# Attention scores from two 256-column products per head, with the two parts of q stacked on the rows

## The chip, the cores and the metric

The kernel runs on one core of one Trainium2 chip. The metric is device time in microseconds (us) of one execution. The engines are TensorE (PE, with its weight loads shown as PEld), VectorE (DVE), ScalarE (ACT), GpSimd (POOL) and SyncE (SP, which issues DMAs). Each works through its own instructions in program order and waits for the others at semaphores.

## The reference

Two residual layers on x of 32 x 192 x 64 x 64. The first normalises in groups, projects to q, k and v, adds 5x5 depthwise convolutions, and attends inside windows of 64 x 4 pixels; the second convolves each channel with a generated 55x55 filter. The part that matters here:

```python
SCALE = (DIM // NUM_HEADS) ** (-0.5)          # DIM 192, 4 heads of 48
q = im2cswin(conv2d(q, w_q5, b_q5, pad=2, groups=DIM) + cape)
k = im2cswin(conv2d(k, w_k5, b_k5, pad=2, groups=DIM) + cape)
vw = im2cswin(v)                              # windows of 64 x 4: 256 tokens
q = q * SCALE
attn = jnp.einsum('whqd,whkd->whqk', q, k)
attn = jax.nn.softmax(attn, axis=-1)
out = jnp.einsum('whqk,whkd->whqd', attn, vw)
```

There are 512 windows (32 images of 16), each with 256 tokens and 4 heads.

## The kernel before

The phases follow one another: filter, projection, depthwise convolutions, attention, statistics, long convolution. The change is in `attention_phase` alone, which takes one window after another. A window's tokens are two blocks of 128; its heads are two pairs, and a head takes 64 rows of the array (48 and padding), so a pair fills 128 rows. `own(e)` (L796) is the half of the rows of head e: 0 to 63 or 64 to 127.

fp32 accuracy of the scores comes from splitting: `turn` (L937) transposes q and k of a window on TensorE into the PSUM tile `ps_t`; ScalarE rounds them into the upper parts `q_hi` and `kz_hi` (`upper_q` L1039, `upper_k` L1044), and VectorE writes what is left into `q_lo` and `kz_lo` (`lower_q` L1109, `lower_k` L1115). `kz_hi` and `kz_lo` have one stretch of 256 keys for each head of a pair, with zeros on the rows of the other head, so that one product over 128 rows and 512 columns gives the scores of both heads. `score` (L949) makes three of them for each unit u of a window (a pair of heads times a block of 128 queries, so four units): upper q with upper k, lower q with upper k, upper q with lower k.

For a unit, `rowmax` (L1104) on VectorE takes the negated maximum of each row out of `ps_s`, `exps` (L1062) on ScalarE makes the two exponentials, `turn_probs` (L964) on TensorE transposes them, VectorE and ScalarE in turn copy them to SBUF (`take_probs`), `weigh` (L973) multiplies by v, ScalarE takes the result to SBUF (`take_out`, L1055), `turn_back` (L990) transposes it again, and `scale` (L1126) on VectorE divides by the sums. `statistics` (L1137) adds 5 or 6 statistics instructions on VectorE in 12 of an image's 16 windows.

The order on each engine is written out by hand: `window` of TensorE (L1000), `window` of ScalarE (L1069) and `image` of VectorE (L1147). `ps_s` and `ps_p` have two buffers and `ps_t` has one. So `turn` of window n+2 waits until `lower_k` of window n+1 has read `ps_t`. On TensorE it stands behind the `turn_back` that waits for ScalarE's `take_out`, and ahead of the first score of window n+1:

```python
if u == 1:
    if not first:
        turn_back(n - 1, 1)
    if ahead >= 2:
        turn(n + 2, p)
```

The semaphores `turned_hi` and `turned_lo` count the upper and the lower parts: three each for a window.

Of the kernel before, what the change touches and what calls it, by code (L numbers as in the profile page):

```python
# [740 lines left out]
def attention_phase(nc, a, qkv, qkc, x1, stats):  # L741
# [5 lines left out]
    with ExitStack() as ctx:  # L747
# [12 lines left out]

        q_hi = [sb(f"c_q_hi{i}", [P, 2 * TOKENS], F32R) for i in range(2)]
        q_lo = [sb(f"c_q_lo{i}", [P, 2 * TOKENS], F32R) for i in range(2)]
        kz_hi = [sb(f"c_kz_hi{i}", [P, 2, 2, TOKENS], F32R) for i in range(2)]
        kz_lo = [sb(f"c_kz_lo{i}", [P, 2, 2, TOKENS], F32R) for i in range(2)]
        prob = sb("c_prob", [P, 4, 2, TOKENS])
# [83 lines left out]
        @block.gpsimd  # L851
        def _(pool):
            for p in range(2):
                pool.memset(qk[p][:, :, :, :], 0.0).then_inc(cleared, 1)
                pool.memset(vs[p][:, :, :, :], 1.0).then_inc(cleared, 1)
                pool.memset(kz_hi[p][:, :, :, :].bitcast(F32), 0.0).then_inc(cleared, 1)
                pool.memset(kz_lo[p][:, :, :, :].bitcast(F32), 0.0).then_inc(cleared, 1)
                pool.sem_inc(x1_stored[p], 16)
                pool.sem_inc(st_stored[p], 16)
            pool.sem_inc(x1_made, 2)  # L860
            pool.wait_ge(cleared, 8)


            def stage_qk(i, w):
                h, p = w // HW, w % 2
                if w % HW == 0:
                    pool.wait_ge(qk_landed[h], i * 32 + 32)
                if not (isinstance(i, int) and i * 16 + w < 2):
                    pool.wait_ge(turned, i * 16 + (w - 1))
                pool.sem_inc(passed, 1)  # L870
                for s in range(2):
                    dst = qk[p][:, s, :, :].rearrange("p b (h d) -> p b h d", h=HEADS)[:, :, :, 0:HD]
                    m = pool.tensor_copy(dst, pair(rqk[h][:, s, :], w % HW))
                m.then_inc(qk_staged, 1)

            def stage_v(i, w):
                h, p = w // HW, w % 2
                if w % HW == 0:
                    pool.wait_ge(v_landed[h], i * 32 + 32)
                if not (isinstance(i, int) and i * 16 + w < 2):  # L880
                    pool.wait_ge(pv, i * 32 + 2 * w)
                pool.sem_inc(passed, 1)
                pool.tensor_copy(vs[p][:, :, :, 0:HD], pair(rv[h][:, :], w % HW)).then_inc(v_staged, 1)

            def sum_cx(i, w):

                h = w // HW
                if w % HW == 0:
                    pool.wait_ge(cx_landed[h], i * 32 + 32)
                pool.tensor_tensor(pair(rcx[h][:, 0, :], w % HW), pair(rcx[h][:, 0, :], w % HW),  # L890
                                   pair(rcx[h][:, 1, :], w % HW), ALU.add).then_inc(cx_summed, 1)

            def finish(i, w):

                h = w // HW
                if w % HW == 0:
                    pool.wait_ge(x1_stored[h], i * 16 + 16)
                    if not (isinstance(i, int) and i == 0):
                        pool.wait_ge(bn_done, i * 2 + (h - 1))
                pool.wait_ge(scaled, i * 16 + (w + 3))  # L900
                pool.wait_ge(cx_summed, i * 16 + (w + 1))
                pool.tensor_tensor(pair(x1t[h][:, :], w % HW),  # L902
                                   attn[w % 2][:, :].rearrange("p (b h d) -> p b h d", b=2, h=HEADS),
                                   pair(rcx[h][:, 0, :], w % HW), ALU.add).then_inc(x1_made, 1)

            def image(i, first, last):
                for w in range(2 * HW):
                    if w + 2 < 2 * HW:
                        stage_qk(i, w + 2)
                    elif not last:  # L910
                        stage_qk(i + 1, w + 2 - 2 * HW)
                    if w + 1 < 2 * HW:
                        stage_v(i, w + 1)
                        sum_cx(i, w + 1)
                    elif not last:
                        stage_v(i + 1, 0)
                        sum_cx(i + 1, 0)
                    if w:
                        finish(i, w - 1)
                    elif not first:  # L920
                        finish(i - 1, 2 * HW - 1)

            stage_qk(0, 0)
            stage_qk(0, 1)
            stage_v(0, 0)
            sum_cx(0, 0)
            image(0, True, False)
            with pool.Fori(1, IMAGES - 1) as i:
                image(i, False, False)
            image(IMAGES - 1, False, True)  # L930
            finish(IMAGES - 1, 2 * HW - 1)

        @block.tensor
        def _(pe):


            def turn(n, p):  # L937

                pe.wait_ge(qk_staged, n + 1)
                if not (isinstance(n, int) and n == 0):  # L940
                    pe.wait_ge(turned_lo, n * 3)
                for s in range(2):
                    for two in range(2):
                        for b in range(2):
# [4 lines left out]
            def score(n, u, p):  # L949

                two, b = u // 2, u % 2
                if u == 0:
                    pe.wait_ge(turned_lo, n * 3 + 3)
                if not (isinstance(n, int) and n * 4 + u < 2):
                    pe.wait_ge(expd, n * 8 + 2 * (u - 1))
                out = ps_s[:, u % 2, :]
                queries = slice(two * TOKENS + b * P, two * TOKENS + (b + 1) * P)
                keys = lambda t: t[p][:, two, :, :].rearrange("p e t -> p (e t)")
                pe.matmul(out, q_hi[p][:, queries], keys(kz_hi), start=True, stop=False)
                pe.matmul(out, q_lo[p][:, queries], keys(kz_hi), start=False, stop=False)  # L960
                m = pe.matmul(out, q_hi[p][:, queries], keys(kz_lo), start=False, stop=True)  # L961
                m.then_inc(scores, 1)

            def turn_probs(n, u):  # L964
# [73 lines left out]
        def _(act):  # L1038
            def upper_q(n, p):  # L1039

                act.wait_ge(turned, n + 1)
                act.activation(q_hi[p][:, :], ps_t[:, 0, :], ACT.Copy, scale=SCALE).then_inc(turned_hi, 1)

            def upper_k(n, p, e):  # L1044
                act.activation(kz_hi[p][own(e), :, e, :], ps_t[own(e), 1, :].rearrange("p (a t) -> p a t", a=2),
                               ACT.Copy).then_inc(turned_hi, 1)

            def take_probs(n, h):
# [54 lines left out]
        def _(dve):  # L1103
# [4 lines left out]

            def lower_q(n, p):  # L1109

                dve.wait_ge(turned_hi, n * 3 + 1)
                dve.scalar_tensor_tensor(q_lo[p][:, :], ps_t[:, 0, :], SCALE, q_hi[p][:, :].bitcast(F32),
                                         ALU.mult, ALU.subtract).then_inc(turned_lo, 1)

            def lower_k(n, p, e):  # L1115
                dve.wait_ge(turned_hi, n * 3 + (2 + e))
                dve.tensor_tensor(kz_lo[p][own(e), :, e, :], ps_t[own(e), 1, :].rearrange("p (a t) -> p a t", a=2),
                                  kz_hi[p][own(e), :, e, :].bitcast(F32), ALU.subtract).then_inc(turned_lo, 1)

# [456 lines left out]
```

## Time and profile before

| | us |
|---|---|
| median of 3 runs | 13784.93 (13774.96 to 13785.68) |
| the profiled execution, its own time | 13782.02 |
| span of its instructions | 13780.3 |
| busy: PE | 13293.6 (96%) |
| busy: DVE | 11159.9 (81%) |
| busy: ACT | 8256.3 (60%) |
| busy: POOL | 4977.2 (36%) |

Busy is the time in which an engine had at least one instruction of the program in work; matmuls are pipelined and their ends are modelled, so overlapping matmuls make TensorE look fuller than its array is. The attention phase lies from about 4580 to 8966 us of the span. A row of a timeline has the start and the length of an instruction (or of several of one kind, merged, with their count), and in brackets the idle time ahead of it with what ended that.

### The profile page before, as it was taken

The numbers are of one execution on the slowest core, as the hardware profiler recorded it, in microseconds if no ns is written. First come the engines' busy times: TensorE is split into PE (matmuls) and PEld (weight loads), VectorE is DVE, ScalarE is ACT, GpSimd is POOL, SyncE is SP. The second block draws the span as 40 slices with busy tenths as digits, with TensorE's granted clock in tenths as the row PEclk, the third lists the DMA queues.
The fourth block names the chain that finished last, engine by engine and source line by source line (L and its number), as shares of the span: only waits on it lengthen the run. The fifth ranks groups of instructions, "written<-read, shape, count | busy, mean of one in ns | idle before, by whom it ended". The sixth has DMA issues, their size and how long they took to land. (4 is left out here: it accounts for less than half of the span.)

```text
span 13780.3 us, 232173 instructions
## 1 busy us (share of the span) xinstructions
PE 13293.6 (96%) x75776; PEld 11022.1 (80%) x75776; DVE 11159.9 (81%) x14321; ACT 8256.3 (60%) x10990; POOL 4977.2 (36%) x4380
## 2 busy tenths in 40 slices
PE   6999989999999899999999999969999999999999
PEld 5999967777777677777777777759999999999999
DVE  5666656666666688888888888879999999999999
ACT  4777733333333577777777777735555555555555
POOL 1111122222222466666666666623333333333332
PEclk9999999999999999999999999989999999999999
DMA  5999888888887555555555555444444444544443
GB/s 157 256 255 257 243 264 262 261 261 260 261 261 254 143 141 140 142 139 142 141 140 138 140 139 139 116 116 126 127 129 114 127 126 127 129 115 127 126 127 90
DMA packets 1788987, 2327.31 MB, mean 169 GB/s; under 512 B 43522, under 2 KB 1544898, under 8 KB 1739074
## 3 DMA queue, kind: packets, MB, share of 16 engines
q1 hardware_dynamic: 1702658, 1839.83, 44.5%
q0 software_dynamic: 86016, 484.84, 15.9%
q14 instruction: 302, 2.47, 0.1%
q8 instruction: 11, 0.18, 0.0%
HBM read 1507.09 MB, written 817.40 MB: 169 GB/s over the span
## 5 line engine op out<-in xcount | busy, mean ns | idle before, releaser
L77 PE MATMUL e_ps<-e_xh,e_th 128*128 128x480 f32 (+7 forms) x8640 | 2947.7, 341 | 70.1 <-DVE e_xl L1459 69.7
L79 PE MATMUL e_ps<-e_xh,e_tl 128*128 128x480 f32 (+7 forms) x8640 | 2955.2, 342 | 0.0
L78 PE MATMUL e_ps<-e_xl,e_th 128*128 128x480 f32 (+7 forms) x8640 | 2948.3, 341 | 0.0
L1106 DVE TENSOR_REDUCE c_nmax<-c_ps_s 128x2 f32<-128x512 f32 x2048 | 1407.0, 687 | 764.5 <-PE c_ps_s L961 710.8
L1066 ACT ACTIVATE c_prob<-c_ps_s,c_nmax 128x256 f32<-128x256 f32 x4096 | 1717.6, 472 | 407.8 <-DVE c_nmax L1106 380.9
L1397 POOL TENSOR_TENSOR e_g<-e_t 128x3777 f32<-128x3777 f32 x192 | 1246.1, 6490 | 1433.4 <-DVE e_xl L1459 1410.4
L77 PEld LDWEIGHTS e_ps<-e_xh,e_th 128*128 128x128 f32 x8640 | 1621.7, 188 | 158.3 <-DVE e_xl L1459 73.9
L78 PEld LDWEIGHTS e_ps<-e_xl,e_th 128*128 128x128 f32 x8640 | 1623.9, 188 | 86.7
L79 PEld LDWEIGHTS e_ps<-e_xh,e_tl 128*128 128x128 f32 x8640 | 1622.4, 188 | 80.6
L1429 ACT ACTIVATE e_th<-e_g 128x1920 fp32r<-128x1920 f32 x384 | 1581.5, 4118 | 7.3 <-PE e_ps L79 3.7
L674 ACT ACTIVATE b_th<-b_t 128x384 fp32r<-128x384 f32 x576 | 522.7, 907 | 1716.5 <-PE b_ps L79 1675.0
L77 PE MATMUL b_ps<-b_xh,b_th 128*128 128x512 f32 x3456 | 1484.9, 430 | 50.7 <-DVE b_xl L689 50.7
L1456 DVE TENSOR_TENSOR e_tl<-e_g,e_th 128x1920 fp32r<-128x1920 f32 x384 | 1521.6, 3962 | 9.2 <-ACT e_th L1429 5.1
L79 PE MATMUL b_ps<-b_xh,b_tl 128*128 128x512 f32 x3456 | 1491.7, 432 | 0.0
L78 PE MATMUL b_ps<-b_xl,b_th 128*128 128x512 f32 x3456 | 1488.1, 431 | 0.0
L654 POOL DMA_DIRECT2D b_t<-in_w x1152 | 595.1, 517 | 2142.7 <-DVE b_tl L686 2040.0
L969 PEld LDWEIGHTS c_ps_p<-c_ident,c_prob 128*128 128x128 f32 x8192 | 1018.1, 140 | 282.6 <-issue 0.8
L969 PE MATMUL c_ps_p<-c_ident,c_prob 128*128 128x128 f32 x8192 | 1225.7, 272 | 0.0
L1429 ACT ACTIVATE e_th<-e_t 128x1920 fp32r<-128x1920 f32 x192 | 783.4, 4080 | 721.6 <-PE e_ps L79 669.0
L467 ACT ACTIVATE a_tok<-a_ps 128x576 f32<-128x576 f32 x832 | 956.5, 1191 | 398.4 <-PE a_ps L525 374.2
L902 POOL TENSOR_TENSOR c_x1t<-c_attn,c_rcx 128x384 f32<-128x384 f32 x512 | 624.1, 1219 | 1431.3 <-DVE c_attn L1133 1425.9
L985 PE MATMUL c_ps_w<-c_probT,c_v 128*64 128x256 f32 x8192 | 1110.0, 392 | 0.6 <-issue 0.3
(151 smaller groups left out, 27677.7 us busy)
## 6 DMA issues: line engine op xcount, KB each, us to landing
e_t<-kpad POOLq DMA_DIRECT2D x384, 944.8 KB, 10.6
b_t<-in_w POOLq DMA_DIRECT2D x1152, 96.0 KB, 5.8
q<-a_tok SPq DMA_DIRECT2D x32, 3072.0 KB, 17.0
k<-a_tok SPq DMA_DIRECT2D x64, 1536.0 KB, 10.1
v<-a_tok SPq DMA_DIRECT2D x32, 3072.0 KB, 20.0
b_raw_v<-v SPq DMA_DIRECT2D x24, 4096.0 KB, 29.3
b_raw_q<-q SPq DMA_DIRECT2D x24, 4096.0 KB, 17.6
b_raw_k<-k SPq DMA_DIRECT2D x24, 4096.0 KB, 31.8
```

The costliest lines, as they stand in the source:

```text
L77: pe.matmul(out, w_hi, x_hi, start=start, stop=False)
L78: pe.matmul(out, w_hi, x_lo, start=False, stop=False)
L79: return pe.matmul(out, w_lo, x_hi, start=False, stop=stop)
L467: act.activation(place(k), product(k), ACT.Copy).then_inc(prod_free[slot(k)], 1)
L902: pool.tensor_tensor(pair(x1t[h][:, :], w % HW), attn[w % 2][:, :].rearrange("p (b h d) -> p b h d", b=2, h=HEADS), pair(rcx[h][:, 0, :], ...
L969: m = pe.transpose(ps_p[:, u % 2, e * TOKENS + kb * P:e * TOKENS + (kb + 1) * P], prob[:, u, e, kb * P:(kb + 1) * P], ident[:, :])
L985: m = pe.matmul(ps_w[HP * e:HP * (e + 1), 0:TOKENS], vs[p][:, kb, 2 * two + e, :], probT[two][:, e, kb, :, :].rearrange("p b t -> p (b t)" ...
L1066: act.activation(prob[:, h, b, :], ps_s[:, h % 2, b * TOKENS:(b + 1) * TOKENS], ACT.Exp, bias=nmax[:, h, b:b + 1]).then_inc(expd, 1)
L1106: dve.tensor_reduce(nmax[:, h, :], ps_s[:, h % 2, :].rearrange("p (b t) -> p b t", b=2), AX.X, ALU.max, negate=True).then_inc(maxed, 1)
L1397: pool.tensor_tensor(g[:, :], t[p][:, 0:TL55 - PW], t[p][:, PW:TL55], ALU.subtract).then_inc(g_made, 1)
L1429: act.activation(taps(th[s][:, :]), matrices(p, s), ACT.Copy).then_inc(hi, 1)
L1456: dve.tensor_tensor(taps(tl[s][:, :]), matrices(j % 2, s), taps(th[s][:, :].bitcast(F32)), ALU.subtract).then_inc(lo, 1)
```

## The change

`q_hi` and `q_lo` become one tile `qs[p]` of [128, 2, 512]: for head e of a pair, the rows `own(e)` hold the upper part of q and the other 64 rows, which were multiplied by zeros before, hold its lower part. `kz_hi` holds the upper part of k on both halves of the rows, so that one product of 256 columns gives upper and lower q with upper k; `kz_lo` keeps its zeros, and a second product of 256 columns gives upper q with lower k. A unit's scores then come from four products of 256 columns where there were three of 512.

For this, ScalarE writes upper q in two instructions of 64 rows (one of 128 before) and upper k in four of 64 rows (two before), and VectorE writes lower q in two of 64 rows (one of 128 before). The counts of the semaphores follow: 6 upper and 4 lower parts for a window. `lower_q` waits for the upper part of its head; `lower_k` of head e waits until both writes of upper k of that head are done. The two zero fills of `kz_hi` are gone.

```diff
-        q_hi = [sb(f"c_q_hi{i}", [P, 2 * TOKENS], F32R) for i in range(2)]
-        q_lo = [sb(f"c_q_lo{i}", [P, 2 * TOKENS], F32R) for i in range(2)]
+        qs = [sb(f"c_qs{i}", [P, 2, 2 * TOKENS], F32R) for i in range(2)]
...
-                pool.memset(kz_hi[p][:, :, :, :].bitcast(F32), 0.0).then_inc(cleared, 1)
...
-                    pe.wait_ge(turned_lo, n * 3)
+                    pe.wait_ge(turned_lo, n * 4)
...
-                    pe.wait_ge(turned_lo, n * 3 + 3)
+                    pe.wait_ge(turned_lo, n * 4 + 4)
...
-                out = ps_s[:, u % 2, :]
                 queries = slice(two * TOKENS + b * P, two * TOKENS + (b + 1) * P)
-                keys = lambda t: t[p][:, two, :, :].rearrange("p e t -> p (e t)")
-                pe.matmul(out, q_hi[p][:, queries], keys(kz_hi), start=True, stop=False)
-                pe.matmul(out, q_lo[p][:, queries], keys(kz_hi), start=False, stop=False)
-                m = pe.matmul(out, q_hi[p][:, queries], keys(kz_lo), start=False, stop=True)
+                for e in range(2):
+                    out = ps_s[:, u % 2, e * TOKENS:(e + 1) * TOKENS]
+                    pe.matmul(out, qs[p][:, e, queries], kz_hi[p][:, two, e, :], start=True, stop=False)
+                    m = pe.matmul(out, qs[p][:, e, queries], kz_lo[p][:, two, e, :], start=False, stop=True)
...
-                act.activation(q_hi[p][:, :], ps_t[:, 0, :], ACT.Copy, scale=SCALE).then_inc(turned_hi, 1)
+                for e in range(2):
+                    act.activation(qs[p][own(e), e, :], ps_t[own(e), 0, :], ACT.Copy, scale=SCALE).then_inc(turned_hi, 1)
...
             def upper_k(n, p, e):
                 act.activation(kz_hi[p][own(e), :, e, :], ps_t[own(e), 1, :].rearrange("p (a t) -> p a t", a=2),
                                ACT.Copy).then_inc(turned_hi, 1)
+                act.activation(kz_hi[p][own(1 - e), :, e, :], ps_t[own(e), 1, :].rearrange("p (a t) -> p a t", a=2),
+                               ACT.Copy).then_inc(turned_hi, 1)
...
-                dve.wait_ge(turned_hi, n * 3 + 1)
-                dve.scalar_tensor_tensor(q_lo[p][:, :], ps_t[:, 0, :], SCALE, q_hi[p][:, :].bitcast(F32),
-                                         ALU.mult, ALU.subtract).then_inc(turned_lo, 1)
+                for e in range(2):
+                    dve.wait_ge(turned_hi, n * 6 + (1 + e))
+                    dve.scalar_tensor_tensor(qs[p][own(1 - e), e, :], ps_t[own(e), 0, :], SCALE,
+                                             qs[p][own(e), e, :].bitcast(F32), ALU.mult, ALU.subtract).then_inc(turned_lo, 1)
...
-                dve.wait_ge(turned_hi, n * 3 + (2 + e))
+                dve.wait_ge(turned_hi, n * 6 + (4 + 2 * e))
```

ScalarE's order in one window before, from the exponentials of unit 1 on (`c_kz_hi` is upper k, `c_prob` the exponentials, `c_outT` the taken result, `c_probT` the copied probabilities, `c_q_hi` upper q):

```order
L1045 ACTIVATE c_kz_hi<-c_ps_t 64x2x256
L1066 ACTIVATE c_prob<-c_ps_s,c_nmax 128x256 x2
L1060 ACTIVATE c_outT<-c_ps_w 128x256
L1052 ACTIVATE c_probT<-c_ps_p 128x4x128
L1066 ACTIVATE c_prob<-c_ps_s,c_nmax 128x256 x2
L1042 ACTIVATE c_q_hi<-c_ps_t 128x512
L1066 ACTIVATE c_prob<-c_ps_s,c_nmax 128x256 x2
L1045 ACTIVATE c_kz_hi<-c_ps_t 64x2x256
L1060 ACTIVATE c_outT<-c_ps_w 128x256
```

and the same stretch of ScalarE with the change (`c_qs` is the stacked q):

```order
L1044 ACTIVATE c_kz_hi<-c_ps_t 64x2x256
L1046 ACTIVATE c_kz_hi<-c_ps_t 64x2x256
L1067 ACTIVATE c_prob<-c_ps_s,c_nmax 128x256 x2
L1061 ACTIVATE c_outT<-c_ps_w 128x256
L1053 ACTIVATE c_probT<-c_ps_p 128x4x128
L1067 ACTIVATE c_prob<-c_ps_s,c_nmax 128x256 x2
L1041 ACTIVATE c_qs<-c_ps_t 64x512 x2
L1067 ACTIVATE c_prob<-c_ps_s,c_nmax 128x256 x2
L1044 ACTIVATE c_kz_hi<-c_ps_t 64x2x256
L1046 ACTIVATE c_kz_hi<-c_ps_t 64x2x256
L1061 ACTIVATE c_outT<-c_ps_w 128x256
```

Nothing changes places; each write of upper k (L1046 behind L1044) and of upper q has a second one behind it, and one of those stands ahead of the exponentials and the `take_out` of each half of the window.

VectorE's order in one window before, from the reciprocals of `scale` on (`c_attn` is the divided result, `c_q_lo` lower q, `c_nmax` a row maximum, `c_kz_lo` lower k):

```order
L1130 RECIPROCAL c_rden<-c_ps_o 128x8
L1133 TENSOR_TENSOR c_attn<-c_ps_o,c_rden 128x384
L1112 SCALAR_TENSOR_TENSOR c_q_lo<-c_ps_t,c_q_hi 128x512
L1106 TENSOR_REDUCE c_nmax<-c_ps_s 128x2 x2
L1123 COPY c_probT<-c_ps_p 128x4x128
L1117 TENSOR_TENSOR c_kz_lo<-c_ps_t,c_kz_hi 64x2x256 x2
```

and with the change:

```order
L1132 RECIPROCAL c_rden<-c_ps_o 128x8
L1135 TENSOR_TENSOR c_attn<-c_ps_o,c_rden 128x384
L1114 SCALAR_TENSOR_TENSOR c_qs<-c_ps_t,c_qs 64x512 x2
L1107 TENSOR_REDUCE c_nmax<-c_ps_s 128x2 x2
L1125 COPY c_probT<-c_ps_p 128x4x128
L1119 TENSOR_TENSOR c_kz_lo<-c_ps_t,c_kz_hi 64x2x256 x2
```

One instruction of 128 rows for lower q has become two of 64 rows, in the same place ahead of the next row maximum.

## Rows read from the trace of the kernel before

**Rows 1.** Windows: stretch, its us, busy PE PEld DVE ACT POOL, clock, DMA share, GB/s

```profile
8980.00:9040.00 60.00, 5.64 (x7) 2.03 (x8) 31.18 (x19) 1.28 (x1) 0.20 (x1) 0.53 0.28 109
4700.00:8900.00 4200.00, 4167.73 (x27513) 3024.74 (x27512) 3445.09 (x7371) 3190.73 (x7369) 2550.54 (x2456) 1.00 0.54 139
```

**Rows 2.** The view of tile c_ps_s: its row maximum (count, min/median/max ns, first and last start)

```profile
L1106 DVE TENSOR_REDUCE c_nmax<-c_ps_s x2048: 670/691/694, 4585.4 to 8964.4; 128x2 f32<-128x512 f32 x187
```

**Rows 3.** The waits, 5000 to 8900 us: total us, times, longest us

```profile
DVE c_nmax L1106 <- issue: 36.5, 28, 1.5
```

**Rows 4.** The timeline of DVE, one window of the attention: start us, us, instruction

```profile
7010.60 0.69 DVE L1106 TENSOR_REDUCE c_nmax<-c_ps_s 128x2 f32<-128x512 f32 x1 [1.24 <-PE c_ps_s L961]
...
7012.04 0.56 DVE L1133 TENSOR_TENSOR c_attn<-c_ps_o,c_rden 128x384 f32<-128x384 f32 x1
7012.51 0.68 DVE L1112 SCALAR_TENSOR_TENSOR c_q_lo<-c_ps_t,c_q_hi 128x512 fp32r<-128x512 f32 x1
7013.11 0.68 DVE L1106 TENSOR_REDUCE c_nmax<-c_ps_s 128x2 f32<-128x512 f32 x1
7013.71 0.89 DVE L1143 BATCH_NORM_STATS2 c_st<-c_x1t 128x6 f32<-128x96 f32 x5
7014.51 0.68 DVE L1106 TENSOR_REDUCE c_nmax<-c_ps_s 128x2 f32<-128x512 f32 x1
...
7015.70 1.40 DVE L1117 TENSOR_TENSOR c_kz_lo<-c_ps_t,c_kz_hi 64x512 fp32r<-64x512 f32 x2
7017.13 0.69 DVE L1106 TENSOR_REDUCE c_nmax<-c_ps_s 128x2 f32<-128x512 f32 x1
7018.98 0.69 DVE L1106 TENSOR_REDUCE c_nmax<-c_ps_s 128x2 f32<-128x512 f32 x1 [1.16 <-PE c_ps_s L961]
```

**Rows 5.** The timeline of PE at the end of that window

```profile
7017.15 1.09 PE L945 MATMUL c_ps_t<-c_ident,c_qk 128*128 128x128 f32 x8
7018.00 0.48 PE L959 MATMUL c_ps_s<-c_kz_hi,c_q_hi 128*128 128x512 f32 x1
7018.32 0.39 PE L960 MATMUL c_ps_s<-c_kz_hi,c_q_lo 128*128 128x512 f32 x1
7018.55 0.39 PE L961 MATMUL c_ps_s<-c_kz_lo,c_q_hi 128*128 128x512 f32 x1
```

**Rows 6.** The view of tile c_ps_t: the splits into upper and lower part

```profile
L1045 ACT ACTIVATE c_kz_hi<-c_ps_t x1024: 577/588/598, 4579.9 to 8954.9; 64x512 fp32r<-64x512 f32 x171
...
L1042 ACT ACTIVATE c_q_hi<-c_ps_t x512: 597/598/600, 4579.4 to 8950.4; 128x512 fp32r<-128x512 f32 x171
L1112 DVE SCALAR_TENSOR_TENSOR c_q_lo<-c_ps_t,c_q_hi x512: 678/680/693, 4580.0 to 8952.7; 128x512 fp32r<-128x512 f32 x171
```

**Rows 7.** The timeline of ACT, the same window

```profile
7012.05 0.58 ACT L1045 ACTIVATE c_kz_hi<-c_ps_t 64x512 fp32r<-64x512 f32 x1
7012.53 0.37 ACT L1060 ACTIVATE c_outT<-c_ps_w 128x256 f32<-128x256 f32 x1
...
7013.87 0.83 ACT L1066 ACTIVATE c_prob<-c_ps_s,c_nmax 128x256 f32<-128x256 f32 x2
7014.73 0.59 ACT L1045 ACTIVATE c_kz_hi<-c_ps_t 64x512 fp32r<-64x512 f32 x1
7015.35 0.84 ACT L1066 ACTIVATE c_prob<-c_ps_s,c_nmax 128x256 f32<-128x256 f32 x2
7016.08 0.39 ACT L1060 ACTIVATE c_outT<-c_ps_w 128x256 f32<-128x256 f32 x1
```

**Rows 8.** The timeline of PE in the long convolution, products of 288 columns

```profile
10003.37 0.29 PE L77 MATMUL e_ps<-e_xh,e_th 128*128 128x288 f32 x1
10003.50 0.29 PE L78 MATMUL e_ps<-e_xl,e_th 128*128 128x288 f32 x1
```

**Rows 9.** POOL by line in the attention phase: busy us, mean ns, idle before

```profile
L873 POOL COPY c_qk<-c_rqk 128x384 f32<-128x384 f32 x1024 | 839.4, 856 | 13.3 <-DMA c_rqk<-k_conv 13.3
...
L856 POOL MEMSET c_kz_hi<- 128x1024 f32 x1 | 0.9, 942 | 0.0
```

More of the change, by code:

```diff
@@ L860, in _ @@
             pool.sem_inc(x1_made, 2)
-            pool.wait_ge(cleared, 8)
+            pool.wait_ge(cleared, 6)
             def stage_qk(i, w):
```

## The prediction

> **What bounds the kernel now.** The change touches the attention phase alone, so I first look at how that phase runs. The windows view shows for 4200 us of it PE busy 4167.73 us, DVE 3445.09, ACT 3190.73, at a granted clock of 1.00 [rows 1]. That invites the reading that TensorE is the bound. But matmul records overlap, so I look next at how a window repeats. The row maximum runs 2048 times, four to a window, from 4585.4 to 8964.4 us [rows 2]: 4379.0 / 511.75 = **8.56 us a window**. In that time DVE is busy 0.82 x 8.56 = 7.02 us and ACT 0.76 x 8.56 = 6.50 us.
>
> What takes 8.56 us? The timeline of VectorE shows one real wait, at the row maximum of unit 0 of the next window: 1.24 and 1.16 us, for the third score product [rows 4]. Followed back from there, the work closes in a loop that I call the **vector loop**. From `rowmax` of unit 0 to `lower_q`: 7010.60 to 7012.51, 1.91 us. `lower_q` to `rowmax` of unit 1: 0.60. From there past five statistics to `rowmax` of unit 2: 1.40 (0.80 of it the statistics, 7013.71 to 7014.51). To `lower_k`: 1.19. Both `lower_k`: 1.40, to 7017.10 [rows 4]. Then TensorE starts `turn`, at 7017.15, 0.05 later: it had waited for `ps_t`. It takes 0.85 until the first score product at 7018.00; the third starts at 7018.55 and ends 0.39 later, and 0.04 after that comes the next `rowmax`, at 7018.98 [rows 4, 5]. That is 0.98 from the first product. Sum: 1.91 + 0.60 + 1.40 + 1.19 + 1.40 + 0.05 + 0.85 + 0.98 = 8.38 us. Besides, once an image (28 times) VectorE waits 36.5 / 28 = 1.3 us for its own issue [rows 3], or 0.08 a window. So 8.46 of 8.56 us are explained. TensorE is part of this loop for under 2 us; most of it is VectorE's own order.
>
> **The change, part by part.**
>
> *Score products.* The 288-column products of the long convolution start 0.13 us apart [rows 8], those of 512 columns 0.23 [rows 5]. A straight line through both gives 0.12 for 256 columns; the ends I allow are 0.11 (eight 128-column transposes with their weight loads take 0.85, so 0.106 each [rows 5]) and 0.13. The first spacing is 0.09 longer than the others, 0.32 against 0.23 [rows 5]. So the fourth product starts 0.21 + 0.12 + 0.12 = 0.45 us after the first, lasts some 0.28 (the 288-column one 0.29 [rows 8]), and with the 0.04 the row maximum starts 0.77 after the first product, not 0.98: **0.21 saved for each unit**, 0.84 a window on TensorE. Only one unit's score lies in the loop; the rest becomes idle time.
>
> *Lower q.* An instruction on 64 rows takes as long as one on 128: upper k 588 ns, upper q 598 [rows 6]. So each half of lower q takes 0.68 us. What matters is whether neighbours overlap. `lower_q` starts 0.47 behind `scale`'s 0.56 us division, and `rowmax` 0.60 behind it: each start lies some 0.1 us ahead of the other's end [rows 4]. The two `lower_k`, on rows 0 to 63 and then 64 to 127, take 1.40 together, and the row maximum starts at 7017.13, 0.03 behind their end [rows 4]: no overlap where the half of the rows changes. Lower q now reads one half and writes the other. I take no overlap at any of its three borders: 0.12 more ahead of it (0.56 + 0.03 against 0.47), and 2 x 0.71 = 1.42 against 0.60 for it. So **0.94 more on VectorE**, all in the vector loop; the low end, with overlap at all three, is 0.60.
>
> The Trainium skill (VectorE: DVE Perf Modes, section "Two Vector instructions with no wait between them") speaks against the change here: an instruction is held until all earlier ones have finished when an input starts in another group of 32 rows than the last read of the same memory, or its output in another than the last write. The `lower_k` rows agree, though read and write change together there. By that rule all three borders are held, and the loops come out as summed here; with overlap they would be 0.34 shorter.
>
> *Upper q and k.* ScalarE gets three more instructions of 64 rows, 0.59 us each [rows 6], 1.77 a window, so 6.50 becomes some 8.3 us. Where overlap holds, `take_out` follows 0.48 behind upper k of rows 0 to 63; behind upper k of rows 64 to 127 (0.59) the exponentials start 0.62 later, without overlap [rows 7]. I take 0.62 for the second copy of that one; the low end is 0.48.
>
> *The loop that now closes through ScalarE.* `rowmax` of unit 1 to its exponentials 0.69 + 0.03 = 0.72; exponentials to upper k 0.86 (7013.87 to 7014.73); upper k 0.62; exponentials of unit 2 to `take_out` 0.73; `take_out` 0.39 and 0.03 to hand over [rows 7]. TensorE's `turn_back` is two transposes, 0.22; then `turn` 0.85, score 0.98 [rows 5]; `rowmax` of unit 0 to `lower_q` 1.91; `lower_q` 0.60 to `rowmax` of unit 1 [rows 4]. Before: 0.72 + 0.86 + 0.62 + 0.73 + 0.42 + 0.22 + 0.85 + 0.98 + 1.91 + 0.60 = 7.91, hidden behind the 8.38 of the vector loop. With the change: + 0.62 (second copy of upper k) - 0.21 + 0.12 + 0.82 = **9.26 us**. This is the **scalar loop**.
>
> *The vector loop with the change.* 8.38 - 0.21 + 0.94 = 9.11 in windows with five statistics groups, 9.27 with six (0.16 more), and 9.11 - 0.80 = 8.31 with none.
>
> *The rest.* Upper q twice and upper k of rows 0 to 63 twice lie in ScalarE's waits ahead of later exponentials, and TensorE's waits for the new counts are those of the same instructions. Two zero fills of 0.94 us go; POOL's first copies wait 13.3 us for their DMA anyway [rows 9], so they cost nothing, or 1.9 us if that cover were gone. The second copies in the two windows ahead of the steady order cost once, some 3 us. No DMA changes.
>
> *The sum.* The longer loop sets the window: 9.26, with 0.08 for the image's end 9.34. Against 8.56 that is +0.78 us, times 512 windows **+399 us**. The profiled execution took 13782.0 us (span 13780.3), 3 us under the median of 13784.9. So 14181, say **14180 us**. What is late next: `take_out`, and behind it `turn_back` and `turn`; TensorE then idles near 1 us at `turn_back`.
>
> **The rivals.**
>
> *The vector loop alone binds* (0.17): the copies on ScalarE cost no time of their own. For it: ScalarE's rows show overlap behind one of the two upper k. The Trainium skill (ScalarE: Activation LUTs, section "What ACT_TABLE_LOAD costs") says that back-to-back instructions overlap by some 93 ns; by that alone upper k would take 0.49 twice, which the rows of rows 64 to 127 do not show. Then 12 of 16 windows have 9.16 on average and four 8.31: 8.95 + 0.08 = 9.03, + 0.47 x 512 = +241, so 14023.
>
> *Everything overlaps* (0.06): 0.34 less for lower q and 0.14 less for the copy leave 8.78 in the scalar loop and 8.77 in the vector loop: + 0.30 x 512 = +154 us, 13936.
>
> *Faster, because TensorE was the bound* (0.05): if the scores' columns set the window and the engines could slide against each other, the fullest engine would decide, ScalarE with 8.3 us: - 0.26 x 512 = -133 us, 13649. It decides if the second half of lower q adds under 0.3 us to the vector loop, so that this stays under 8.56 less 0.08; with every overlap it adds 0.60. For it speaks PE's 99%; against it `turn`, 0.05 us behind `lower_k`, and the wait of 1.2 us for unit 0's score.
>
> *The change doesn't bring cheaper scores* (0.04): if 256 columns took the 0.23 of 512, the fourth product would start 0.78 after the first, and the row maximum 1.21: 0.44 more, 9.78 with the image's end, + 1.22 x 512 = +625, 14407. The line through 288 and 512 columns speaks against it.
>
> *TensorE's clock falls* (0.03): after the phase, where PE is busy 5.64 of 60 us, the granted clock is 0.53, near 1.2 GHz of 2.4; inside it is 1.00 [rows 1]. If the new idle times brought the lower level, `turn_back`, `turn` and score in the scalar loop, 1.84 us, would double: about 15120. The idle pieces stay near 1 us, so I think it unlikely.
>
> *Both sides cancel* (0.02): within 28 us, 0.2% of the time, which is about what a measurement of this kernel can tell from no change.
>
> **How the numbers follow.** My forecast has 0.63, and its own range is 14140 (0.08 less a window, from the spacings and handovers) to 14300 (0.23 more: the 0.10 that the vector loop before doesn't explain, 0.03 if the products start 0.13 apart, and 0.10 if the two loops, 9.26 and up to 9.27, bind in turn). The range for 8 in 10 reaches down to the vector loop alone: 14010 to 14300; outside it lie 0.06 + 0.05 + 0.04 + 0.03 + 0.02 = 0.20. Faster 0.05, within 0.2% 0.02, slower 0.93.
>
> **What would show it.** Right: a window of 9.2 to 9.4 us; score products 0.12 apart; the two halves of lower q about 1.4 us together, and the next row maximum behind their end; each upper k of rows 64 to 127 with a copy of 0.59 us not overlapping; `turn_back` of TensorE waiting for `c_outT` by nearly 1 us a window; PE well under 99% in the phase at clock 1.00. Wrong: if TensorE's `turn` still waits for `lower_k` in most windows, the scalar loop isn't the one; if halves overlap, 13936; if the window stays under 8.6, VectorE and ScalarE had slack that these loops don't show.

## The result and the profile after

The changed kernel takes 14241.67 us (median of 4, 14235.91 to 14246.07) where the kernel before took 13785.31 on the same chip: a ratio of 1.0333, with a 95% interval of 1.0315 to 1.035, or 456 us slower. The forecast was 14180 us in a range of 14010 to 14300.

The first lines of the page after, and its windows view of the same 4200 us of attention as in [rows 1] (busy us of PE, PEld, DVE, ACT, POOL, then the granted clock):

```profile
span 14234.2 us, 238795 instructions
...
PE 13038.3 (92%) x77824; PEld 10938.2 (77%) x77824; DVE 11649.6 (82%) x14833; ACT 9209.5 (65%) x12526; POOL 4949.6 (35%) x4378
```

```profile
4700.00:8900.00 4200.00, 3546.32 (x26589) 2657.89 (x26586) 3528.32 (x7094) 3703.05 (x7976) 2277.54 (x2216) 0.99 0.49 125
```

TensorE has fallen from 4167.73 us to 3546.32, ScalarE has risen from 3190.73 to 3703.05, VectorE from 3445.09 to 3528.32, in a stretch that holds fewer windows now. No engine is full any more: it is waits that set the time. The granted clock has not fallen to its lower level (0.99 against 1.00).

The row maximum's view, to be read as in [rows 2], gives the length of a window:

```profile
L1107 DVE TENSOR_REDUCE c_nmax<-c_ps_s x2048: 669/692/695, 4581.6 to 9424.9; 128x2 f32<-128x512 f32 x187
```

(9424.9 - 4581.6) / 511.75 = 9.46 us, 0.91 more than before; times 512 that is 465 us, while the span grew by 453.9. So the loss lies wholly in the attention's windows, and the rest of the program has not grown.

The view of tile c_ps_t has the writes of the upper and lower parts, where [rows 6] had one of each q and two of k:

```profile
L1041 ACT ACTIVATE c_qs<-c_ps_t x1024: 577/592/595, 4573.0 to 9411.6; 64x512 fp32r<-64x512 f32 x171
L1114 DVE SCALAR_TENSOR_TENSOR c_qs<-c_ps_t,c_qs x1024: 683/688/694, 4573.7 to 9413.9; 64x512 fp32r<-64x512 f32 x171
L1044 ACT ACTIVATE c_kz_hi<-c_ps_t x1024: 577/591/597, 4574.3 to 9416.2; 64x512 fp32r<-64x512 f32 x171
L1046 ACT ACTIVATE c_kz_hi<-c_ps_t x1024: 588/593/599, 4574.9 to 9416.8; 64x512 fp32r<-64x512 f32 x171
```

Each instruction of 64 rows takes 0.59 us on ScalarE and 0.69 on VectorE, and each count is 1024, two to a window, as expected. One window on VectorE, with five statistics, which answers to [rows 4]:

```profile
7037.71 0.69 DVE L1107 TENSOR_REDUCE c_nmax<-c_ps_s 128x2 f32<-128x512 f32 x1 [1.34 <-PE c_ps_s L959]
...
7039.14 0.56 DVE L1135 TENSOR_TENSOR c_attn<-c_ps_o,c_rden 128x384 f32<-128x384 f32 x1
7039.73 1.41 DVE L1114 SCALAR_TENSOR_TENSOR c_qs<-c_ps_t,c_qs 64x512 fp32r<-64x512 f32 x2
7041.17 0.69 DVE L1107 TENSOR_REDUCE c_nmax<-c_ps_s 128x2 f32<-128x512 f32 x1
7041.89 0.90 DVE L1145 BATCH_NORM_STATS2 c_st<-c_x1t 128x6 f32<-128x96 f32 x5
...
7043.90 1.40 DVE L1119 TENSOR_TENSOR c_kz_lo<-c_ps_t,c_kz_hi 64x512 fp32r<-64x512 f32 x2
7045.32 0.69 DVE L1107 TENSOR_REDUCE c_nmax<-c_ps_s 128x2 f32<-128x512 f32 x1
7046.99 0.69 DVE L1107 TENSOR_REDUCE c_nmax<-c_ps_s 128x2 f32<-128x512 f32 x1 [0.98 <-PE c_ps_s L959]
...
7049.02 1.41 DVE L1114 SCALAR_TENSOR_TENSOR c_qs<-c_ps_t,c_qs 64x512 fp32r<-64x512 f32 x2
```

Row maximum of unit 0 to the next: 7037.71 to 7046.99, 9.28 us. Both halves of lower q take 1.41 us. They start 0.03 behind the division's end (7039.14 + 0.56), and the row maximum of unit 1 starts 0.03 behind theirs: no overlap at either border, nor between them. New is that the statistics also wait for the end of that row maximum: 0.72 behind its start, where it was 0.60.

ScalarE in the same window, as [rows 7]:

```profile
7041.90 0.84 ACT L1067 ACTIVATE c_prob<-c_ps_s,c_nmax 128x256 f32<-128x256 f32 x2 [0.61 <-DVE c_nmax L1107]
7042.76 0.59 ACT L1044 ACTIVATE c_kz_hi<-c_ps_t 64x512 fp32r<-64x512 f32 x1
7043.38 0.60 ACT L1046 ACTIVATE c_kz_hi<-c_ps_t 64x512 fp32r<-64x512 f32 x1
7044.00 0.84 ACT L1067 ACTIVATE c_prob<-c_ps_s,c_nmax 128x256 f32<-128x256 f32 x2
7044.73 0.39 ACT L1061 ACTIVATE c_outT<-c_ps_w 128x256 f32<-128x256 f32 x1
```

The second write of upper k takes 0.62 us from start to start, and so does the one before it. And TensorE from `turn_back` on, as [rows 5]:

```profile
7045.17 0.44 PE L995 MATMUL c_ps_o<-c_ident,c_outT 128*128 128x128 f32 x2 [0.79 <-ACT c_outT L1061]
7045.35 0.78 PEld L944 LDWEIGHTS c_ps_t<-c_ident,c_qk 128*128 128x128 f32 x7
7045.44 1.04 PE L944 MATMUL c_ps_t<-c_ident,c_qk 128*128 128x128 f32 x8
7046.23 0.36 PE L958 MATMUL c_ps_s<-c_kz_hi,c_qs 128*128 128x256 f32 x1
7046.43 0.28 PE L959 MATMUL c_ps_s<-c_kz_lo,c_qs 128*128 128x256 f32 x1
7046.55 0.29 PE L958 MATMUL c_ps_s<-c_kz_hi,c_qs 128*128 128x256 f32 x1
7046.68 0.28 PE L959 MATMUL c_ps_s<-c_kz_lo,c_qs 128*128 128x256 f32 x1
```

`turn_back` waited 0.79 us for the `take_out` that stands behind both writes on ScalarE. `turn` follows it: its first weight load starts 0.05 behind the end of `lower_k` at 7045.30, the same distance as before [rows 4, 5], so in this window both are ready at almost the same time, and these rows alone do not tell which of them holds it. The fourth product starts 0.45 behind the first, and the row maximum 0.76 behind it. Over 3900 us the waits view (total us, times, longest) has the wait for `take_out` first among those of the engines in the loops; it counts both `turn_back` of a window. Of the wait for `lower_k` half is left:

```profile
PE c_ps_o L995 <- ACT c_outT L1061: 578.7, 782, 2.1
DVE c_nmax L1107 <- PE c_ps_s L959: 528.5, 526, 2.2
...
PEld c_ps_t L944 <- DVE c_kz_lo L1119: 15.7, 33, 0.6
```

In the kernel before it was:

```profile
PEld c_ps_t L945 <- DVE c_kz_lo L1117: 32.2, 85, 0.6
```

Adding these rows up as the prediction did for its scalar loop: `rowmax` of unit 1 to exponentials 0.73, to upper k 0.86, two writes 0.62 + 0.62, exponentials to `take_out` 0.73, to `turn_back` 0.44, to `turn` 0.27, to the score 0.79, to `rowmax` of unit 0 0.76, to lower q 2.03, lower q 1.44: 9.29 us. The loop closes on the window's 9.28 to within 0.01.

### The profile page after: what moved, and what is told of

It is laid out like the page before. It is cut to its first block and busy times, and to the rows that moved or that the text cites. A ratio compares the mean times of both kernels' runs of the same rounds, so it can differ in the third digit from the quotient of the medians.

```text
span 14234.2 us, 238795 instructions
## 1 busy us (share of the span) xinstructions
PE 13038.3 (92%) x77824; PEld 10938.2 (77%) x77824; DVE 11649.6 (82%) x14833; ACT 9209.5 (65%) x12526; POOL 4949.6 (35%) x4378
## 5 line engine op out<-in xcount | busy, mean ns | idle before, releaser
L958 PE MATMUL c_ps_s<-c_kz_hi,c_qs 128*128 128x256 f32 x4096 | 1262.5, 330 | 25.1 <-ACT c_prob L1067 4.2
L958 PEld LDWEIGHTS c_ps_s<-c_kz_hi,c_qs 128*128 128x128 f32 x4096 | 775.5, 189 | 478.1 <-issue 413.9
```

The source lines that it names most:

```text
L958: pe.matmul(out, qs[p][:, e, queries], kz_hi[p][:, two, e, :], start=True, stop=False)
```

## The experiments

The kernel before ran beside each group of runs, on chips that differ a little, so ratios to it are compared; the changed kernel's is 1.0333. "A window" below is the median over all images of the distance between row maxima of unit 0.

**Is it the copy on ScalarE?** The second write of upper k is taken away for one head of each pair; its rows of `kz_hi` stay zero.

```diff
-                act.activation(kz_hi[p][own(1 - e), :, e, :], ps_t[own(e), 1, :].rearrange("p (a t) -> p a t", a=2),
-                               ACT.Copy).then_inc(turned_hi, 1)
+                if e != 1:
+                    act.activation(kz_hi[p][own(1 - e), :, e, :], ps_t[own(e), 1, :].rearrange("p (a t) -> p a t", a=2),
+                                   ACT.Copy).then_inc(turned_hi, 1)
```

> The changed kernel without ScalarE's second write of upper k for the head on rows 64 to 127 (left out of the computation: lower q times upper k of every second head). Theory 1, the scalar loop binds and the vector loop lies just under it: the loop through ScalarE loses 0.62 us and stands at 8.64, the vector loop (9.11 with five statistics groups, 9.27 with six, 8.31 with none) takes over, a window falls from 9.46 to about 9.1 to 9.25 us, so 110 to 190 us less than the changed kernel: 14050 to 14130. Theory 2, the vector loop alone binds: no change, 14240 within 30. Theory 3, the fullest engine decides (ScalarE, 0.88 busy): 0.59 us off its work, about 14240 - 300 = 13940.

Measured: 14178.11 us, 1.0301 (1.0284 to 1.0318), some 44 us under the change, the two intervals just touching. That lies between theory 1 (110 to 190) and theory 2 (none within 30), and far from theory 3's 300. The rows of VectorE, and of TensorE's `turn`, show why:

```profile
7007.32 0.69 DVE L1109 TENSOR_REDUCE c_nmax<-c_ps_s 128x2 f32<-128x512 f32 x1 [0.93 <-PE c_ps_s L960]
...
7010.79 0.69 DVE L1109 TENSOR_REDUCE c_nmax<-c_ps_s 128x2 f32<-128x512 f32 x1
7011.51 0.90 DVE L1147 BATCH_NORM_STATS2 c_st<-c_x1t 128x6 f32<-128x96 f32 x5
...
7013.51 1.40 DVE L1121 TENSOR_TENSOR c_kz_lo<-c_ps_t,c_kz_hi 64x512 fp32r<-64x512 f32 x2
...
7014.97 1.09 PE L945 MATMUL c_ps_t<-c_ident,c_qk 128*128 128x128 f32 x8 [0.33 <-DVE c_kz_lo L1121]
...
7016.58 0.69 DVE L1109 TENSOR_REDUCE c_nmax<-c_ps_s 128x2 f32<-128x512 f32 x1 [0.94 <-PE c_ps_s L960]
```

With five statistics a window still takes 9.26 us (7007.32 to 7016.58). Now the vector loop binds (`turn` waits for `lower_k`), and it is longer than the 9.11 of the prediction: the statistics start 0.72 behind the row maximum (7010.79 to 7011.51), not 0.60. In windows without statistics the median falls to 8.83 and 9.17. So in the changed kernel the scalar loop is the longer one in most windows, but by 0.02 us only: 9.28 against 9.26.

The other head's second write, with the same diff and `e != 0`:

> The changed kernel without ScalarE's second write of upper k for the head on rows 0 to 63 (left out: lower q times upper k of the other heads). This write is as long, but lies in no loop that I summed (it stands behind the exponentials of unit 0, and the turn_back that it delays is not the one ahead of turn). Theory 1: no change, 14240 within 30. Theory 2: no change as well. Theory 3, the fullest engine decides: about 13940.

Measured: 14250.46 us, 1.0352 (1.0334 to 1.0369). Its interval overlaps with the change's, and a window stays at 9.29: taking 0.59 us a window off ScalarE gained nothing. This rules out that the fullest engine decides.

**Each half of the cost alone**, added to the kernel before. First lower q in halves that stay on their own rows:

```diff
-                dve.scalar_tensor_tensor(q_lo[p][:, :], ps_t[:, 0, :], SCALE, q_hi[p][:, :].bitcast(F32),
-                                         ALU.mult, ALU.subtract).then_inc(turned_lo, 1)
+                for e in range(2):
+                    dve.scalar_tensor_tensor(q_lo[p][own(e), :], ps_t[own(e), 0, :], SCALE, q_hi[p][own(e), :].bitcast(F32),
+                                             ALU.mult, ALU.subtract).then_inc(turned_lo, 1)
```

> The kernel before with lower q written in two halves of 64 rows, each to its own rows, and nothing else changed. Theory 1 and 2: 0.82 us more in the vector loop: 9.20 with five statistics groups, 9.36 with six, 8.40 with none, mean 9.04, plus 0.10 for the image's end: +0.58 us a window, about +300 us, 14080 (within 80). Theory 3, the fullest engine decides: VectorE's work grows from 7.02 to 7.7 us and stays under 8.56: no change, 13785 within 40.

Measured: 14208.6 us, 1.0324 (1.0306 to 1.0341): nearly the whole loss of the change, by VectorE alone. A window takes 9.35 with five statistics, 9.51 with six, 8.76 to 8.82 with none; the expectation had 9.20, 9.36 and 8.40. So with statistics 0.15 more than expected in the loop, most of it of the same kind as above, without them some 0.4 more, which stays open, and a longer wait at the image's end: 447 us in place of the 300 expected.

Then the second writes of upper k into a spare tile:

```diff
+        kd = sb("c_kd", [P, 2, 2, TOKENS], F32R)
...
+                act.activation(kd[own(1 - e), :, e, :], ps_t[own(e), 1, :].rearrange("p (a t) -> p a t", a=2),
+                               ACT.Copy).then_inc(turned_hi, 1)
```

> The kernel before with ScalarE's second write of upper k of both heads into a spare tile, three products and lower q as before. The scalar loop grows from 7.91 to 8.53 and passes the vector loop of 8.38 by a little. Theory 1: a window of 8.6 to 8.9 us, +30 to +180 us, 13815 to 13965, far less than the whole change. Theory 2: no change, 13785 within 30. Theory 3: ScalarE's work grows to 7.7 us, under 8.56: no change.

Measured: 14060.67 us, 1.022 (1.0203 to 1.0237): 299 us, well over the upper end of 180. Windows take 8.92 and 9.26 in turn, far over the scalar loop's 8.53. The rows of ScalarE and of TensorE show a loop that I had not summed:

```profile
6999.91 0.84 ACT L1069 ACTIVATE c_prob<-c_ps_s,c_nmax 128x256 f32<-128x256 f32 x2 [0.61 <-DVE c_nmax L1109]
7000.64 0.58 ACT L1046 ACTIVATE c_kz_hi<-c_ps_t 64x512 fp32r<-64x512 f32 x1
7001.24 0.59 ACT L1048 ACTIVATE c_kd<-c_ps_t 64x512 fp32r<-64x512 f32 x1
7001.86 0.38 ACT L1063 ACTIVATE c_outT<-c_ps_w 128x256 f32<-128x256 f32 x1
...
7009.19 0.84 ACT L1069 ACTIVATE c_prob<-c_ps_s,c_nmax 128x256 f32<-128x256 f32 x2 [0.62 <-DVE c_nmax L1109]
```

```profile
7002.39 0.41 PE L998 MATMUL c_ps_o<-c_ident,c_outT 128*128 128x128 f32 x2 [0.46 <-ACT c_outT L1063]
7002.88 0.49 PE L960 MATMUL c_ps_s<-c_kz_hi,c_q_hi 128*128 128x512 f32 x1
...
7007.49 0.48 PE L960 MATMUL c_ps_s<-c_kz_hi,c_q_hi 128*128 128x512 f32 x1
```

Exponentials of unit 0 at 6999.91, upper k of rows 0 to 63 at 7000.64, its second write at 7001.24, `take_out` at 7001.86: TensorE's other `turn_back` waits for that until 7002.39, and from there TensorE waits for no other engine up to the score at 7007.49; the exponentials of the next window's unit 0 start at 7009.19, 9.28 us after the first. From `turn_back` to the next product it takes 0.49 here and 0.16 in the window behind (7011.67 to 7011.83); TensorE's loop, two windows long, jumps back between the two instructions every second time, and that makes windows of 9.26 and 8.92 in turn. The low half's write, which costs nothing in the changed kernel, lies in the binding loop here. The cheaper products would hide it: three of the four scores lie in this loop, so that by 3 x 0.21 the change takes an estimated 0.63 us out of it.

**What makes two halves so dear?** The two instructions for lower q stay, but on all 128 rows and into a spare tile.

```diff
-                    dve.wait_ge(turned_hi, n * 6 + (1 + e))
-                    dve.scalar_tensor_tensor(qs[p][own(1 - e), e, :], ps_t[own(e), 0, :], SCALE,
-                                             qs[p][own(e), e, :].bitcast(F32), ALU.mult, ALU.subtract).then_inc(turned_lo, 1)
+                    dve.wait_ge(turned_hi, n * 6 + 2)
+                    dve.scalar_tensor_tensor(q_lo[:, e, :], ps_t[:, 0, :], SCALE,
+                                             qs[p][:, e, :].bitcast(F32), ALU.mult, ALU.subtract).then_inc(turned_lo, 1)
```

> The changed kernel with the two instructions for lower q on all 128 rows each, into a spare tile (left out: lower q in the products, whose rows stay zero). Their number and their columns are as in the change; only the half of the rows never changes. Theory A, the borders are held because the half changes: 0.34 us go from the scalar loop (9.28 to 8.94), and 0.46 from the vector loop (9.25 to 8.79, as the instruction after the next row maximum was held too): about -0.34 us a window, -175 us against the changed kernel, near 14065. Theory B, two instructions cost that much wherever they read: no change, 14240 within 30.

Measured: 13983.8 us, 1.0156 (1.014 to 1.0171), 244 us under the change. Most windows take 8.91, as theory A has it (8.94). VectorE's rows:

```profile
7010.66 0.56 DVE L1137 TENSOR_TENSOR c_attn<-c_ps_o,c_rden 128x384 f32<-128x384 f32 x1
7011.13 1.28 DVE L1116 SCALAR_TENSOR_TENSOR c_q_lo<-c_ps_t,c_qs 128x512 fp32r<-128x512 f32 x2
7012.33 0.68 DVE L1109 TENSOR_REDUCE c_nmax<-c_ps_s 128x2 f32<-128x512 f32 x1
7012.92 0.89 DVE L1147 BATCH_NORM_STATS2 c_st<-c_x1t 128x6 f32<-128x96 f32 x5
```

The two start 0.47 behind the division and end after 1.28, not 1.41; the row maximum starts 1.20 behind them, not 1.44, and the statistics 0.59 behind that, not 0.72. All four borders overlap again. That the scalar loop alone makes the 8.91 is not shown, as ScalarE hardly waits in this run (127 of 3900 us). The gain is larger than 0.34 a window gives (175 us) because the wait at the image's end falls too (below).

And with one instruction in place of the two (`q_lo[p][:, :]` from `ps_t[:, 0, :]`):

> The changed kernel with lower q in one instruction of 128 rows into a spare tile (left out: lower q in the products). ScalarE does all its writes of the change, TensorE its four products. Theory 1, VectorE's doubled lower q is most of the loss: 0.96 us go from the scalar loop (9.28 to 8.32) and 1.08 from the vector loop; ScalarE's own work, 8.3 us, and the loop of TensorE with two of ScalarE's writes stand at 8.3 to 8.7: 13740 to 13900. Theory 3, ScalarE's three writes are most of the loss: 14150 or more.

Measured: 13958.77 us, 1.0137 (1.0122 to 1.0153). The second instruction as such costs only 25 us over this one, as other loops bind then (8.85 and 8.96 in turn). The expectation, 13740 to 13900, missed here too. As in the spare-tile run, TensorE's `turn_back` waits for `take_out` behind ScalarE's writes (410.4 us in 3900, 437 times), and `turn` waits for `lower_k` in every second window; which of these loops sets the 8.85 and 8.96 was not separated.

**Which loop binds?** `lower_k` is moved ahead of the copy of the probabilities, in the changed kernel and in the one before.

```diff
-                        if h % 2 == 0:
-                            take_probs(n, h)
                         if h == 0 and not end:
                             for e in range(2):
                                 lower_k(n + 1, 1 - p, e)
+                        if h % 2 == 0:
+                            take_probs(n, h)
```

> The changed kernel with VectorE's two lower_k moved ahead of its copy of the probabilities in unit 0 of each window; the same instructions. That takes 0.60 us out of the vector loop and nothing out of the scalar loop. Theory 1, the scalar loop binds: 9.28 stays, only the windows with six statistics groups fall from 9.41 to 9.28: -15 to -30 us, 14210 to 14230. Theory 2, the vector loop alone binds: -0.5 us a window, about -250 us, 13990.

Measured: 14195.55 us, 1.0309 (1.0293 to 1.0325). All windows but the one at the image's end and often the one behind it now take 9.28: those with six statistics no longer stand out. `turn` now starts 0.5 to 0.6 us behind the end of `lower_k`, and the window has not become shorter. Taking 0.60 us out of the vector loop gains some 33 us, about what the intervals can tell from nothing; the scalar loop binds.

> The kernel before with the same move. The vector loop falls from 8.38 to 7.78, so TensorE's own stream binds next: some 8.2 us of loads and products and 0.17 at every second window's jump, 8.28 and 0.09 for the image's end. Theory 1: from 8.56 to about 8.37 us a window, -95 us, ratio 0.993. If the vector loop was the only bound with nothing close behind: -0.6 us a window, -300 us, ratio 0.978. If TensorE's stream was the bound all along: no change.

Measured: 13716.17 us, 0.9964 (0.995 to 0.9977); it computes all that the kernel before does, in another order. **This version beats both kernels**, the one before by 0.4% and the changed one by 3.6%. Windows take 8.26 and 8.50 in turn, 8.38 on average where I had 8.28: TensorE's own stream stands there, right behind the vector loop, and took half of what I expected from the move. Its rows show no wait in two windows, and a `turn_back` that is followed by the next product after 0.14 us in one and 0.35 in the other, where its loop jumps:

```profile
7006.62 0.38 PE L997 MATMUL c_ps_o<-c_ident,c_outT 128*128 128x128 f32 x2
7006.76 0.48 PE L959 MATMUL c_ps_s<-c_kz_hi,c_q_hi 128*128 128x512 f32 x1
...
7014.88 0.38 PE L997 MATMUL c_ps_o<-c_ident,c_outT 128*128 128x128 f32 x2
7015.23 0.49 PE L959 MATMUL c_ps_s<-c_kz_hi,c_q_hi 128*128 128x512 f32 x1
```

**What the products alone are worth.** The four products of 256 columns stay; upper k is written once, lower q in one instruction into a spare tile.

```diff
-                act.activation(kz_hi[p][own(1 - e), :, e, :], ps_t[own(e), 1, :].rearrange("p (a t) -> p a t", a=2),
-                               ACT.Copy).then_inc(turned_hi, 1)
...
+                dve.wait_ge(turned_hi, n * 4 + 2)
+                dve.scalar_tensor_tensor(q_lo[p][:, :], ps_t[:, 0, :], SCALE, qs[p][:, 0, :].bitcast(F32),
+                                         ALU.mult, ALU.subtract).then_inc(turned_lo, 1)
```

> The changed kernel with its four products of 256 columns, but upper k written once and lower q in one instruction of 128 rows into a spare tile (left out: lower q with upper k). Only TensorE's part of the change and the halves of upper q are left. By the loops: vector loop 8.38 - 0.21 = 8.17 with five statistics groups, 8.33 with six, 7.4 with none; scalar loop 7.70; TensorE's stream 8.2 - 0.84 = 7.4 and 0.2 at every second window. Theory 1: windows of 8.17, 8.33 and about 7.7, mean 8.1 with 0.09 for the image's end 8.2: -0.36 us against the kernel before, -185 us, ratio 0.987. If the score were in no loop: ratio 1.000. If TensorE's stream was all that bound: -0.84 us, -430 us, ratio 0.969.

Measured: 13638.98 us, 0.9903 (0.9887 to 0.992): 134 us won. Windows with five statistics take 8.16 and 8.29 in turn and those with six 8.32, where the loop gave 8.17 and 8.33; those without statistics take 7.95 and 8.29 in turn instead of 7.7. So the vector loop sets the 8.16 and the 8.32, and something else the 8.29 of every second window.

> The same with VectorE's two lower_k ahead of its copy of the probabilities (same part left out). The vector loop falls to 7.57, 7.73 and 6.8; the scalar loop stays at 7.70, TensorE's stream at 7.4 to 7.6. Theory 1: windows of about 7.7 to 7.8, 7.85 with the image's end: -0.7 us against the kernel before, -360 us, ratio 0.974. That would show that the move of lower_k alone was stopped by TensorE's stream. If it was stopped by something else: near the run without the move.

Measured: 13605.35 us, 0.9878 (0.9862 to 0.9895), with windows of 7.95 and 8.29 to 8.53 in turn, not 7.75. So TensorE's stream was not all that stood behind the vector loop. The halves of upper q on ScalarE, 1.2 us where it was 0.6, are the part of the change that is still in it, and the rows of a window of 7.95 have them in its chain:

```profile
7000.01 1.20 ACT L1044 ACTIVATE c_qs<-c_ps_t 64x512 fp32r<-64x512 f32 x2
7000.05 0.69 DVE L1108 TENSOR_REDUCE c_nmax<-c_ps_s 128x2 f32<-128x512 f32 x1 [0.81 <-PE c_ps_s L962]
...
7001.23 0.84 ACT L1068 ACTIVATE c_prob<-c_ps_s,c_nmax 128x256 f32<-128x256 f32 x2
```

The exponentials of unit 0 start 0.02 behind the second half of upper q and 0.49 behind the end of their row maximum; upper k and `take_out` follow, TensorE's `turn_back` waits for that until 7002.95, and from there TensorE waits for nothing up to the score ahead of the next row maximum, at 7008.00. No run takes these halves away, so what they cost is not measured.

## Why the prediction was right, and where it was off

- **Score products: right.** 0.45 us from first to fourth start, and 0.76 to the row maximum, against 0.45 and 0.77.
- **Lower q and its borders: three right, one missed.** The step reads "I take no overlap at any of its three borders", and the three measured 0.03 behind the end each. A fourth was missed: the next VectorE instruction that reads SBUF after lower q (the statistics, or `lower_k` in windows without them) loses its overlap too, 0.72 against 0.60. The Trainium skill's rule (VectorE: DVE Perf Modes, section "Two Vector instructions with no wait between them") counts the last read for SBUF and PSUM apart: the row maximum between reads PSUM alone, so the last SBUF read is lower q's second half. The trace agrees with it at this border as well, and the run on all rows, where the fourth border overlaps again (0.59), shows that it is the half of the rows that counts. So the prediction's sentence that by that rule "the loops come out as summed here" left out this border.
- **Upper k: right.** 0.62 for the second write, no overlap on rows 64 to 127.
- **The scalar loop: right.** 9.26 forecast, 9.28 measured; moving `lower_k` in the changed kernel showed that it is this loop that binds. The time alone could not have shown it, as the vector loop by itself would have given almost the same.
- **The vector loop: mis-sized.** Forecast at 9.11, it is 9.26 in the run without the high half's copy, 0.12 of the difference from the fourth border. So the two loops nearly tie, and the windows with six statistics take 9.41.
- **The image's end: mis-sized.** The sum carried 0.08 us a window over from before. VectorE's wait there grew from a median of 1.29 us to 1.95, and the window with it takes a median of 11.72 us, 2.44 over the others: 2.44 / 16 = 0.15. In the rows below, the row maximum starts 1.95 us behind the end of the statistics, which the view puts down to TensorE, long done by then:

```profile
7162.96 1.06 DVE L1145 BATCH_NORM_STATS2 c_st<-c_x1t 128x6 f32<-128x96 f32 x6
7165.97 0.69 DVE L1107 TENSOR_REDUCE c_nmax<-c_ps_s 128x2 f32<-128x512 f32 x1 [1.95 <-PE c_ps_s L959]
```

- **The sum.** 12 windows of 9.28, 3 of 9.41 and one of 11.72 (the fourth with six statistics) have a mean of 9.46; the forecast was 9.34. The missing 0.12 is 0.02 for the loop, 0.02 for the other windows with six statistics and 0.07 for the image's end, but for rounding; the forecast was 62 us low.
- **"What bounds the kernel now": incomplete.** I called the vector loop the bound and TensorE a part of it under 2 us. In windows without statistics that loop is only 7.58, yet they take 8.27 and 8.54 in turn, and of those with five statistics only every second one takes the loop's 8.38, the others 8.54: TensorE's stream binds in these, and stands right behind the vector loop in the rest, as the move of `lower_k` before showed (50 us won, not 300). The one window of [rows 4, 5] is one in which `turn` did wait. This did not spoil the sum, as the change takes 0.84 us off that stream.
- **"Upper q twice and upper k of rows 0 to 63 twice lie in ScalarE's waits": for upper k right for the change alone.** Taking its second write away gained nothing, but the same write added to the kernel before lies in the binding loop. Upper q was not tested by itself.

The rival of the vector loop alone was close in time, but not the case: shortening that loop by 0.60 us a window gained 33 us. The faster rival is ruled out by the run with the halves of lower q alone, which is 3.2% slower with TensorE's work unchanged. The parts do not add: 447 us for lower q, 299 for the writes of upper k, 134 won by the products (with the halves of upper q) make 612, against 456 together, since the longest loop counts and not the sum.

## What to carry to other kernels

Where several engines hand work round, sum the loops of waits and not the engines' busy time: a saving on an engine that is 99% busy bought 1% here, while one doubled instruction on an engine with 18% idle, not overlapping its neighbours, cost over 3%. Splitting an instruction over two halves of the rows costs its length again and the overlap at every border where the half changes, up to the next instruction that reads the same memory. A loop that is hidden in one kernel can be the longest in the next, so re-sum all of them after each edit.

## What the runs showed of the hardware

- Two lower q of 128 rows take 1.20 us from the first's start to the next instruction, two of 64 rows on different halves 1.44.
- ScalarE behaves alike: 0.48 us from an upper k of rows 0 to 63 to `take_out` [rows 7], 0.60 where a write to the other half follows, 0.62 around rows 64 to 127.
- VectorE's wait at its loop's jump, once an image, is 1.29 us before, 1.95 in the change, 1.97 with only lower q halved, and 0.39 with lower q on all rows, which has as many instructions as the change, so their number does not explain it. At the two of the 31 borders between images that lie outside the loop (on entering and leaving it) the kernels before and after have no such wait. The traces do have a transfer of 8 KB of instructions at each jump, and in all twelve kernels the row maximum starts 1.88 to 2.13 us behind the start of one: it starts 0.71 ahead of the end of the statistics before, 0.03 behind it in the change and with lower q halved, and 1.53 ahead with lower q on all rows (medians). So the wait goes with the fetching of the instructions behind the jump. That it is the cause is argued from this timing, and why the transfer starts earlier in one kernel than in another stays open.
